# Experts from float16 halves, and query rows laid out by group, in a four-layer attention and mixture-of-experts kernel

## What was changed

The weights of layer 1 (router, both expert layers, bias) and the normalised input are split into float16 halves, and each product becomes three; the weights are scaled by 64 first, and the results scaled back where they are read. The logits are made with experts on the partitions (products of 512 columns), copied out and turned by eight transposes. The combination weights are split into two halves on eight rows, brought to rows by products with the identity, after five of the six first-layer tiles, and spread by one float16 product of K=8 over twice-stored expert rows. The weighted hidden values are split as well, high halves on ScalarE and low halves on VectorE; the second layer goes input chunk by input chunk over three output banks. The bias takes two products. In `qa` and `qb` the two halves of a group now lie side by side, so that a placed row is one piece of 1024 float16 elements where it was two of 512.

```diff
+COMBINE_AFTER = 5
...
-        qa = sb("qa", [P, BLOCKS, GH, HALF], F16)
-        qb = sb("qb", [P, BLOCKS, GH, HALF], F16)
+        qa = sb("qa", [P, CH, GH, TOK], F16)
+        qb = sb("qb", [P, CH, GH, TOK], F16)
...
-        expert = qa32[0:EXPERTS, at:at + C]
-        fc2b = qa32[0:EXPERTS, at + C:at + 2 * C]
-        combt = qa32[0:EXPERTS, at + 2 * C:at + 2 * C + TOK]
+        logt = qa32[0:EXPERTS, at + 2 * C:at + 2 * C + TOK]
+        expert = qa32[0:2 * EXPERTS, at:at + C]
+        fc2b = qa32[0:2 * EXPERTS, at + C:at + 2 * C]
+
+        def both(memory, at, n):
+
+            return memory[:, at:at + 2 * CH * n].rearrange("p (b a n) -> p b a n", b=2, a=CH)
+
+        fc1_16, fc2_16 = both(qfull16, 0, C), both(qfull16, 2 * CH * C, C)
+        router16 = both(stage16, 0, EXPERTS)
+        at = 2 * CH * EXPERTS
+        expert16, bias_hi, bias_lo = (stage16[0:2 * EXPERTS, at + C * i:at + C * (i + 1)] for i in range(3))
+        at += 3 * C
+        combt = stage16[0:2 * EXPERTS, at:at + TOK]
+        comb16 = stage16[:, at + TOK:at + TOK + 2 * EXPERTS * KT].rearrange("p (e k) -> p e k", e=2 * EXPERTS)
+        hw16 = [piece(values16, a) for a in range(2)]
...
-                    if t == 0:
-                        to = dst[HD * r:HD * r + HD, NHALF * g:NHALF * g + NHALF, j, :]
-                        own = own.rearrange("p (c n) -> p c n", c=NHALF)
-                    else:
-                        to = dst[HD * r:HD * r + HD, g, j, :]
+                    to = dst[HD * r:HD * r + HD, g, j, :]
...
-                                what[j:P:GH, :, :].rearrange("p g (c n) -> p (g c) n", c=NHALF))\
+                                what[j:P:GH, :, :])\
...
-            sp.dma_start(expert, expert_in).then_inc(moe_in, 16)
-            sp.dma_start(fc2b, fc2b_in).then_inc(moe_in, 16)
+            for i in range(2):
+                rows = slice(EXPERTS * i, EXPERTS * (i + 1))
+                sp.dma_start(expert[rows, :], expert_in).then_inc(moe_in, 16)
+                sp.dma_start(fc2b[rows, :], fc2b_in).then_inc(moe_in, 16)
...
-                              qa[0:3 * HD + 1, b, j, :], True, False)
-                    last = mm(banks[:, j, :], kb[:, b // NHALF, j, chunk(t)], qb[:, b, j, :], False, True)
+                              qa[0:3 * HD + 1, b // NHALF, j, half(b % NHALF)], True, False)
+                    last = mm(banks[:, j, :], kb[:, b // NHALF, j, chunk(t)],
+                              qb[:, b // NHALF, j, half(b % NHALF)], False, True)
...
-                pe.wait_ge(moe_in, 16 * 5)
-                pe.wait_ge(lay["xn"], CH * NHALF)
-
+                pe.wait_ge(lay["fc_lo"], FC_PARTS - 1)
+                for c in range(NHALF):
+                    pe.wait_ge(xn_lo, CH * NHALF + CH * (c + 1))
+                    for a in range(CH):
+                        for i, j in PRODUCTS:
+                            last = mm(banks[0:EXPERTS, 2 + c, :], router16[:, i, a, :], xn16[:, j, a, half(c)],
+                                      a + i + j == 0, a + i == CH)
+                last.then_inc(lay["logt_full"], 1)
+
+                def first_layer(n):
+
+                    c, m = n // CH, n % CH
+                    if n >= 4:
+                        pe.wait_ge(lay["gelu"], n - 3)
+                    for a in range(CH):
+                        for i, j in PRODUCTS:
+                            last = mm(banks[:, 4 + n % 4, :], fc1_16[:, i, a, chunk(m)], xn16[:, j, a, half(c)],
+                                      a + i + j == 0, a + i == CH)
+                    last.then_inc(lay["fc1_full"], 1)
+
+                first_layer(0)
+                pe.wait_ge(lay["logt"], 1)
                 for k in range(KT):
-                    for a in range(CH):
-                        last = mm(banks[:, 0, EXPERTS * k:EXPERTS * k + EXPERTS], xn_o[:, a, chunk(k)],
-                                  router[:, a, :], a == 0, a == CH - 1)
+                    last = nc.tensor.transpose(banks[:, 0, EXPERTS * k:EXPERTS * k + EXPERTS],
+                                               logt[:, chunk(k)], ident[0:EXPERTS, 0:EXPERTS])
                 last.then_inc(lay["logits_full"], 1)
-                n = 0
-                for c in range(NHALF):
-                    for m in range(CH):
-                        if n >= 4:
-                            pe.wait_ge(lay["gelu"], n - 3)
-                        for a in range(CH):
-                            last = mm(banks[:, 4 + n % 4, :], fc1[:, a, chunk(m)], xn_o[:, a, half(c)],
-                                      a == 0, a == CH - 1)
-                        last.then_inc(lay["fc1_full"], 1)
-                        n += 1
+                for n in range(1, COMBINE_AFTER):
+                    first_layer(n)
                 pe.wait_ge(lay["combined"], 1)
                 for k in range(KT):
-                    last = nc.tensor.transpose(banks[0:EXPERTS, 2 + k // QT, chunk(k % QT)],
-                                               small[:, 5, :, k], ident[:, :])
+                    last = mm(banks[0:2 * EXPERTS, 2 + k // QT, chunk(k % QT)], comb16[:, :, k], ident16[:, :],
+                              True, True)
                 last.then_inc(lay["ct_full"], 1)
+                for n in range(COMBINE_AFTER, CH * NHALF):
+                    first_layer(n)
                 pe.wait_ge(lay["ct_ready"], 1)
                 n = 0
                 for c in range(NHALF):
@@ -1171,18 +1201,24 @@
 
                         if n >= 2:
                             pe.wait_ge(lay["hidden"], n - 1)
-                        mm(banks[:, n % 2, :], expert[:, chunk(m)], combt[:, half(c)], True, True)\
+                        mm(banks[:, n % 2, :], expert16[:, chunk(m)], combt[:, half(c)], True, True)\
                             .then_inc(lay["weight_full"], 1)
                         n += 1
                 pe.wait_ge(lay["gelu"], CH * NHALF)
                 for c in range(NHALF):
-                    pe.wait_ge(lay["hidden"], CH * (c + 1))
                     for o in range(CH):
                         at = banks[:, 2 + c * CH + o, :]
-                        mm(at, fc2b[:, chunk(o)], combt[:, half(c)], True, False)
-                        for a in range(CH):
-                            last = mm(at, fc2[:, a, chunk(o)], hidden_w[:, a, half(c)], False, a == CH - 1)
-                        last.then_inc(lay["fc2_full"], 1)
+                        mm(at, bias_hi[:, chunk(o)], combt[:, half(c)], True, False)
+                        mm(at, bias_lo[0:EXPERTS, chunk(o)], combt[0:EXPERTS, half(c)], False, False)
+                    for a in range(CH):
+                        pe.wait_ge(lay["hidden_lo"], CH * c + a + 1)
+                        for o in range(CH):
+                            at = banks[:, 2 + c * CH + o, :]
+                            for i, j in PRODUCTS:
+                                last = mm(at, fc2_16[:, i, a, chunk(o)], hw16[j][:, a, half(c)],
+                                          False, a + i == CH)
+                            if a == CH - 1:
+                                last.then_inc(lay["fc2_full"], 1)
...
+                elif l == 1:
+                    act.wait_ge(moe_in, 16 * 7)
+                    act.wait_ge(o_scaled, scaled_count(0))
+                    act.wait_ge(L[0]["o_ready"], 2)
+                    for dst, src, scale in ((router16[:, 0, :, :], router, WUP), (fc1_16[:, 0, :, :], fc1, WUP),
+                                            (bias_hi, fc2b, WUP), (fc2_16[:, 0, :, :], fc2, WUP),
+                                            (expert16, expert, 1.0)):
+                        nc.scalar.activation(dst, src, ACT.Copy, scale=scale).then_inc(L[1]["fc_hi"], 1)
...
-                if l != 1:
-                    for c in range(NHALF):
-                        for a in range(CH):
-                            act.wait_ge(L[l]["xn"], CH * c + a + 1)
-                            nc.scalar.activation(xn16[:, 0, a, half(c)], xfull[:, a, half(c)], ACT.Copy).then_inc(xn_hi, 1)
...
+                act.wait_ge(lay["logt_full"], 1)
+                nc.scalar.activation(logt, banks[0:EXPERTS, 2:4, :], ACT.Copy).then_inc(lay["logt"], 1)
                 act.wait_ge(lay["logits"], 1)
                 nc.scalar.activation(small[:, 1, :, :], small[:, 0, :, :], ACT.Exp).then_inc(lay["exped"], 1)
-                n = 0
-                for c in range(NHALF):
-                    for m in range(CH):
-                        act.wait_ge(lay["fc1_full"], n + 1)
-                        nc.scalar.activation(hidden[:, m, half(c)], banks[:, 4 + n % 4, :], ACT.Gelu,
-                                             bias=col("fc1b", m)).then_inc(lay["gelu"], 1)
-                        n += 1
-                act.wait_ge(lay["ct_full"], 1)
-                nc.scalar.activation(combt[:, :], banks[0:EXPERTS, 2:4, :], ACT.Copy).then_inc(lay["ct_ready"], 1)
+                for n in range(CH * NHALF):
+                    c, m = n // CH, n % CH
```

(97 more changed lines are left out.)

## The computation

```python
def _L1_conv_ref(x, router_w, router_b, fc1_w, fc1_b, fc2_w, fc2_b):   # E = 4, TOPK = 2, HD = 96
    xt = x.reshape(b, h * w, c)
    logits = jnp.einsum('bsc,ec->bse', xt, router_w) + router_b
    probs = jax.nn.softmax(logits, axis=-1)
    topk_w, topk_idx = jax.lax.top_k(probs, TOPK)
    topk_w = topk_w / (jnp.sum(topk_w, axis=-1, keepdims=True) + 1e-08)
    combine = jnp.sum(jax.nn.one_hot(topk_idx, E, dtype=xt.dtype) * topk_w[..., None], axis=-2)
    hmid = jax.nn.gelu(jnp.einsum('bsc,ehc->bseh', xt, fc1_w) + fc1_b, approximate=False)
    hw = hmid * combine[..., None]
    out = jnp.einsum('bseh,ech->bsc', hw, fc2_w)
    out = out + jnp.einsum('bse,ec->bsc', combine, fc2_b)
...
    x = x + _L0_conv_ref(_gn(x), ...)
    x = x + _L1_conv_ref(_gn(x), ...)
    x = x + _L2_conv_ref(_gn(x), ...)
    x = x + _L3_conv_ref(_gn(x), ...)
```

## Baseline

| | before |
|---|---|
| time, median of 3 | 1013.0 us |
| profiled execution, its own time | 1008.86 us |
| span in the profile | 1007.0 us |
| PE busy | 903.3 us (90%) |
| PE weight load busy | 351.8 us (35%) |
| DVE (VectorE) busy | 630.6 us (63%) |
| ACT (ScalarE) busy | 466.0 us (46%) |
| POOL (GpSimd) busy | 505.3 us (50%) |
| mean granted TensorE clock | 0.942 |

### Profiler output for the unedited kernel

One profiled execution on the slowest core, in us unless ns is written; L12 is line 12 of the kernel. 1 busy time (PEld: TensorE's weight loads), 2 busy tenths in 40 slices (PEclk: granted clock), 3 DMA queues, 4 the chain that ended last, 5 costly groups with the idle time before them and its releaser, 6 DMA issues.

```text
span 1007.0 us, 13010 instructions
## 1 busy us (share of the span) xinstructions
PE 903.3 (90%) x5382; PEld 351.8 (35%) x5382; DVE 630.6 (63%) x955; ACT 466.0 (46%) x466; POOL 505.3 (50%) x191
## 2 busy tenths in 40 slices
PE   3999987999999996997848999999996989999988
PEld 2345531333333235433613333333233332222223
DVE  5997779766766353326529766766346487777723
ACT  2386551555555620402700455555543525656660
POOL 0011001688999940000320488988950409888890
PEclk9999995999999997877979899999997989999999
DMA  7024613110000012000692000000011000000001
GB/s 219 1 63 73 86 31 92 38 43 12 12 12 2 11 58 79 1 0 1 141 142 55 9 2 12 12 5 9 12 36 59 1 1 1 12 12 8 7 11 62
DMA packets 28099, 36.32 MB, mean 36 GB/s; under 512 B 7620, under 2 KB 20732, under 8 KB 28040
## 3 DMA queue, kind: packets, MB, share of 16 engines
q1 hardware_dynamic: 25480, 29.20, 11.8%
q0 software_dynamic: 2560, 6.30, 3.6%
HBM read 14.79 MB, written 1.57 MB: 16 GB/s over the span
## 4 chain that ended last, share of the span: by engine, by line
PE 69%; DVE 17%; ACT 6%; POOL 4%; issue 2%; DMA 1%; SPq 1%; POOLq 0%; DVEq 0%; ACTq 0%
PE banks L630 69%; DVE negmax_half L1630 6%; DVE negmax_half L1654 4%; POOL probs L572 4%; DVE probs L1594 2%; DMA ka<-stage 1%; SPq L413 1%; ACT probs L1269 1%; DVE stats L1792 1%; ACT ka L1380 1%; DVE xn_o L1524 1%; ACT probs L1272 1%; ACT wproj L1239 0%; DVE x L1798 0%; DVE values L1519 0%
## 5 line engine op out<-in xcount | busy, mean ns | idle before, releaser
L1654 DVE TENSOR_REDUCE negmax_half<-banks 128x1 f32<-128x512 f32 x384 | 252.3, 689 | 114.1 <-PE banks L630 113.7
L572 POOL TENSOR_TENSOR probs<-probs,arena 128x2048 f32<-128x2048 f32 x52 | 236.0, 4539 | 111.7 <-ACT arena L1430 67.1
L630 PE MATMUL banks<-ka,qa 96*128 96x512 f16 x384 | 154.4, 405 | 21.3 <-DMA ka<-stage 13.0
L1630 DVE TENSOR_REDUCE negmax_half<-banks 128x1 f32<-128x512 f32 x192 | 119.6, 683 | 51.6 <-PE banks L630 51.5
L630 PE MATMUL banks<-qa,ka 97*128 97x512 f16 x384 | 148.0, 385 | 1.2 <-ACT probs L1430 1.2
L630 PE MATMUL banks<-qb,kb 128*128 128x512 f16 x384 | 147.0, 383 | 0.0
L1430 ACT ACTIVATE arena<-banks 128x1024 f32<-128x1024 f32 x100 | 101.7, 1024 | 77.4 <-PE banks L630 72.8
L572 POOL TENSOR_TENSOR probs<-probs,stage 128x2048 f32<-128x2048 f32 x26 | 118.4, 4556 | 11.3 <-ACT stage L1430 8.1
L630 PE MATMUL banks<-xn_o,arena 128*128 128x512 f16 x378 | 91.3, 400 | 14.7 <-DVE xn_o L1524 13.9
L630 PE MATMUL banks<-kb 32*128 32x512 f16 x768 | 85.3, 391 | 15.3 <-DVE negmax_half L1630 10.9
L630 PEld LDWEIGHTS banks<-qa,ka 97*128 97x128 f16 x384 | 37.6, 98 | 104.4 <-ACT arena L1430 31.0
(11 more groups left out here) (218 smaller groups left out, 1236.3 us busy)
## 6 DMA issues: line engine op xcount, KB each, us to landing
probs<-in_wqkv SPq DMA_DIRECT2D x6, 576.0 KB, 5.7
qa<-rinv SPq DMA_DIRECT2D x12, 256.0 KB
qa<-in_wqkv SPq DMA_DIRECT2D x3, 576.0 KB, 8.1
wproj<-in_wproj SPq DMA_DIRECT2D x3, 576.0 KB, 4.1
ka<-in_onehot SPq DMA_DIRECT2D x12, 130.0 KB
x<-in_x SPq DMA_DIRECT2D x3, 512.0 KB, 4.5
kb<-in_onehot SPq DMA_DIRECT2D x12, 128.0 KB
qb<-kb POOLq DMA_DIRECT2D x8, 192.0 KB, 8.2
```

The lines of the kernel that those rows point to most:

```text
L572: nc.gpsimd.tensor_tensor(prob(l, b, 0), prob(l, b, 0), prob(l, b, t), ALU.add)\
L630: return nc.tensor.matmul(o, lhs, rhs, start=start, stop=stop, skip_group_check=True)
L1630: nc.vector.tensor_reduce(negmax_half[:, j * QT + tq, h:h + 1], banks[:, GH + j if b == 0 else 6 + n % 2, :], AX.X, ALU.max, negate=True). ...
L1654: nc.vector.tensor_reduce(negmax_half[:, n // 2, n % 2:n % 2 + 1], banks[:, bank_of_maximum(l, b, n), :], AX.X, ALU.max, negate=True).then ...
```

## A guess before measuring

It took TensorE, busy nearly throughout, to bound the expert stage, and a DMA queue moved in 1 KB pieces to hold up the third layer's first keys. Sum: 1013 - 20 - 8 - 2 = 983 us, range 974 to 994.

## Timing with the edit

New time over old: 0.9817, so faster.

| | before | after |
|---|---|---|
| time, median | 1013.62 us (4 runs) | 994.68 us (993.12 to 995.83, 4 runs) |
| ratio of the times, 95% interval | | 0.9817 (0.9802 to 0.9831) |
| profiled execution, its own time | 1008.86 us | 995.83 us |
| span in the profile | 1007.0 us | 994.0 us |
| PE busy | 903.3 us | 888.3 us |

What follows compares the result with a forecast made beforehand.

Steps and rivals of the forecast that it cites:

- the expert stage: Expert stage, 395.2 to about 459 us: 144 float16 products plus waits make 43 us instead of 64, saving 20 us.
- the placement: Third layer's preparation: 2 KB pieces halve their number, so the queue drains and the 13.0 us key wait shrinks about 8 us.
- the small products: Expert stage: logits, spread weights and biases, and 512-column products replacing narrow ones at half clock save more than three-for-one products.
- priced a float16 product at 0.246 us: Expert stage: 512-column float16 product 0.246 us against 0.95 in float32; three for one save a fifth; 144 take 35.4 us.
- 4 us in which TensorE waits for hidden values: Expert stage: 4 us added for TensorE waiting for VectorE's hidden values, within the 43 us.
- 2.5 us for the lower clock behind: Expert stage, second layer: 2.5 us added for products running at a slower clock behind the hidden-value wait.
- What follows the stage: Behind the expert stage: last three residual tiles come close together, so VectorE, at 0.61 us an instruction, adds 1.5 us.
- 20 us of forecast saving: Expert stage with its tail: 43 us instead of 64, plus 1.5 us of VectorE behind, saving 20 us.
- The splitting of the weights: Expert stage's weights: splitting them into halves fits into waits of the normalisation.
- The first attention: First attention's preparation: same moves in longer pieces, but hidden behind other work; estimated saving 2 us.

## Review

### Why the prediction was close in the expert stage and wrong in the placement

**Main cause.** The expert stage in float16 halves is the gain. With that part of the change alone, and the query rows laid out as before, the kernel took 993.06 us, a ratio of 0.9805 (0.9786 to 0.9824) to the kernel before; with both parts it took 994.68 us, a ratio of 0.9817 (0.9802 to 0.9831). From the first logits product to the first projection of the next layer the changed kernel takes 58.00 us, where two profiles of the kernel before took 74.94 and 74.95.

**The expert stage, forecast from 64 to 43 us: close, in part by luck.** It went from 63.0 to 43.5 us between its first and last product. The groups of TensorE's instructions by form in this stage (count, busy us, mean ns) were, before:

```profile
L630 PE MATMUL banks<-qb,qa 128*128 128x512 f32 x36 | 19.7, 689 | 0.0
L630 PE MATMUL banks<-xn_o,qa 128*128 128x512 f32 x36 | 17.1, 636 | 0.0
L630 PE MATMUL banks<-qa 4*128 4x512 f32 x24 | 14.8, 732 | 1.1 <-ACT qa L1461 1.1
L630 PE MATMUL banks<-qa,xn_o 128*128 128x4 f32 x48 | 10.4, 354 | 3.5 <-DVE xn_o L1519 3.5
```

and after:

```profile
L646 PE MATMUL banks<-values,qfull 128*128 128x512 f16 x54 | 14.8, 441 | 0.0
L646 PE MATMUL banks<-xn_o,qfull 128*128 128x512 f16 x54 | 12.2, 380 | 0.0
L646 PE MATMUL banks<-xn_o,stage 128*4 128x512 f16 x18 | 6.9, 569 | 4.0 <-DVE xn_o L1579 4.0
L646 PE MATMUL banks<-stage 8*128 8x512 f16 x12 | 5.4, 479 | 2.4 <-DVE qb L1930 2.4
L646 PE MATMUL banks<-stage 4*128 4x512 f16 x6 | 3.0, 502 | 0.0
```

Read in pairs: second layer 19.7 to 14.8 us, first layer 17.1 to 12.2, spread weights and bias 14.8 to 8.4, logits 10.4 to 6.9. The two large layers gain as much as the small products (9.8 and 9.9 us), which the forecast thought the larger part. It priced a float16 product at 0.246 us, from 54 products that had begun at a lower clock (0.62 in their first 3.8 us), and so had three of them save a fifth of a float32 one. At full clock they save 30% (0.67 us for 0.95). Against that, it priced the products of the logits at the same 0.246 us, and they ran mostly at half clock (0.38 us each). These two errors nearly cancel, and that is luck. It also counted 4 us in which TensorE waits for hidden values and 2.5 us for the lower clock behind; measured are 2.4 us, and 2.8 us (27 products took 8.77 us there and 6.00 us once the clock was up).

**What follows the stage, forecast 1.5 us longer: 2.5 us longer.** From the last product of the second expert layer to the next projection it takes 14.45 us instead of 11.95. The last three residual tiles come together, as forecast, and VectorE ends its work on them 1.1 us later behind that product, so that TensorE stands idle for 3.45 us ahead of the next group norm instead of 2.36. The rest, 1.4 us, the forecast did not have: the norm's first fourteen products take 3.16 us at a granted clock of 0.50 instead of 1.74 us at 1.00. All three profiles with the new expert stage show 3.16 us there, all three with the old one 1.74. So 20 us of forecast saving became 17.0.

Two smaller costs had no term either. The projection behind that norm starts at a clock of 0.50 instead of 0.62; from its start to the first product of the relative-position rows it takes 23.85 us instead of 22.42 (23.7 to 23.9 and 22.4 to 22.6 in three profiles each). And the splitting of the normalised input adds 0.4 us ahead of the logits: from the last projection of layer 0 to the logits 32.72 us, and 32.29 in the profile of the kernel before that had the same clock in the norm between. The splitting of the weights did fit into waits, as forecast: VectorE's last split ahead of the mean ended at 390.20 us, the mean's products at 391.64.

**The placement, forecast 8 us: wrong, and the step that failed.** The step was that the queue of DMA moves ahead of the next attention's first keys drains by its pieces, so that half as many pieces would drain about 8 us sooner. It drains by bytes. With the layout changed alone the kernel took 1011.4 us, a ratio of 0.9977 (0.9958 to 0.9995), and TensorE still waited 11.8 us for the first keys. With the whole change that wait went from 13.0 to 11.4 us, while 7.13 MB went through the queue in 3,971 packets instead of 5,503. When half of the bytes of the relative-position rows were left out in nearly as many pieces, the wait fell to 2.3 us and the kernel to 983.55 us. From the first product of the relative-position rows to the landing of the first keys, three profiles with pieces of 1 KB took 32.5, 32.8 and 33.1 us, and two with pieces of 2 KB 30.9 and 31.2: on average 1.7 us less, where 8 were forecast. Pieces of 2 KB are moved faster than pieces of 1 KB, by 7% where the queue is full (170 against 159 GB/s); the forecast of 8 us out of a queue of some 25 us (500 to 525 us) in effect took them for half again as fast. That the wait was on the path was right: with most of it gone the kernel was 11 us faster than the changed one.

The Trainium skill, DMA: Bandwidth & Descriptors, section Specifications, puts the shortest transfer for line rate at 512 B. The trace agrees but for those 7%: pieces of 1 KB were already long enough. The Trainium skill, SBUF — State Buffer, section Door 1, says that DMA bandwidth goes by the ports that the partitions reach, and that 64 rows do little better than 32. The rows moved here go to 32 partitions at a time, and the fullest stretch of the queue after the change moved 200 GB/s; no run here moved them to more partitions, so this stays untested as the reason.

**The first attention, forecast 2 us: nothing.** Its preparation, from 84.5 to 152.9 us before, took 68.4 us, and 69.2 us after, with the DMA engines at 0.41 and 0.37 of their time. TensorE waited for no DMA there, and no term belonged in the sum.

**The sum.** With the terms as measured, 1013.6 - 17.0 + 0.4 + 1.4 - 1.7 = 996.7 us (the stage with its tail, the splitting of the input, the next projection, the queue); measured 994.68 us, interval 993.6 to 996.5. The rest is less than the chance of the clock: with the layout changed alone the expert stage, whose code is that of the kernel before, took 78.01 us in its profile instead of 74.95, and against that profile the stage gains 20.0 us. Two profiles of the kernel before had spans of 1007.0 and 1013.1 us. Of the 4.1 us by which they differ at the last projection of layer 0 (364.4 and 368.5 us), 2.0 were there when the first attention's preparation began (84.52 and 86.48 us); why was not settled.

### What to carry to other kernels

Before a queue is credited with fewer and longer pieces, ask whether it is bound by pieces or by bytes. Here two runs told them apart: the same bytes in half the pieces, and half of the rows' bytes in nearly as many pieces. Splitting float32 into three float16 products paid in this stage bound by TensorE: 30% of each large product at full clock, and as much again in all from narrow and K=4 products. Behind a new or longer wait of TensorE, ask at which clock the next products will run: ahead of the norm here it was half clock behind 3.45 us of idle time and full clock behind 2.36, in three profiles of three each.

### What was not expected of the hardware

The granted clock behind an idle stretch is partly chance. Ahead of the norm of layer 1 TensorE stood idle for 3.21 us in both profiles of the kernel before; the fourteen products behind it took 1.74 us (granted clock 1.00) in one and 3.16 us (0.50) in the other. The Trainium skill, TensorE: Matmul & The Clock Gate, Part 1, says that the number of products at the lower clock varies between executions of the same kernel; the trace agrees, by this pair. And a profile of a tuned kernel can be 6 us away from the next one of the same code, so stage differences carry a comparison better than the spans; but the old expert stage itself took 74.94, 74.95 and 78.01 us in three profiles, and one profile of each kernel is not enough.
